# A decoder layer with routed experts: the table of routed tiles in two parts, an earlier register load, and the last additions on DVE

### What is the reference?

```python
def _L0_attn_ref(x, Uq, Vq, bq, Uk, Vk, bk, Uv, Vv, bv):      # 8 heads of 16, low-rank q, k, v
    ...
    scores = jnp.einsum('bqhd,bkhd->bhqk', q, k) / DH ** 0.5
    attn = jax.nn.softmax(scores, axis=-1)
    out = jnp.einsum('bhqk,bkhd->bqhd', attn, v)
    return out.reshape(b_, s_, D)

def _L0_xattn_ref(queries, keys, values, ...):                # 16 heads of 8, 64 context rows
    ...
    out = jnp.einsum('bhqk,bkhd->bqhd', probs, v)
    return out @ Wo + bo

def _L0_ffn_ref(x, router_w, experts_bias, w1, w3, w2, sw1, sw3, sw2):
    D, H, E, K, S = (128, 256, 8, 2, 1)
    xf = x.reshape(-1, d)
    shared_out = ...                                          # silu(xf sw1) * (xf sw3) @ sw2
    logits = xf @ router_w.T + experts_bias
    rw, sel = jax.lax.top_k(logits, K)
    rw = jax.nn.softmax(rw.astype(jnp.float32), axis=-1).astype(x.dtype)
    cw = (jax.nn.one_hot(sel, E, dtype=x.dtype) * rw[..., None]).sum(axis=1)
    g = jnp.einsum('td,edh->teh', xf, w1)
    u = jnp.einsum('td,edh->teh', xf, w3)
    eo = jax.nn.silu(g) * u
    moe_out = jnp.einsum('te,teh,ehd->td', cw, eo, w2)
    return (moe_out + shared_out).reshape(b, l, d)

x = _layernorm(x + _L0_attn_ref(x, ...), axis=-1)
x = _layernorm(x + _L0_xattn_ref(x, ctx_1024, ctx_1024, ...), axis=-1)
x = _layernorm(x + _L0_ffn_ref(x, ...), axis=-1)
```

### Which lines change?

- The tile table is made twice. The first part is made of the counts of batches 0 to 5: six batches put 24 times 128 rows among eight experts, so at least 24 - 7 = 17 whole tiles are full by then, and 17 are taken. The second part holds the other 22 tiles, of all batches' counts less those taken. The total stays 39. Each part is three functions, `count_tiles`, `span_tiles`, `fill_tables`, with other steps between those of the second.
- The semaphore of the scatters is split: the loads of tiles 0 to 16 wait for the scatters of six batches and 14 steps of the table, those from 17 on for all the rest.
- PE reads the expert of tile n + 1 into its register (`fetch`) right after the up matmuls of tile n, and no longer ahead of its own up matmuls.
- At the end DVE makes both additions; GpSimd makes the whole of rs and nb (`finish3`), and the chunks are of 4, 4, 4, 2 and 2 tiles in place of four of 4.
- The lists of steps of PE, DVE, ACT and GpSimd are in a new order, from the first batch on. Steps of cross-attention, routing, placing and scattering stand earlier in them. On PE `up(0)` stands behind `rank(5)`, where it stood ahead of `rank(4)`; on DVE the first table stands behind `place_rows(5)` and ahead of `make_hid(0)`.

The diff, cut to its core; of the lists only the stretches around `up(0)` and the tables are shown:

```diff
-ROUTE, RPOOL, PLACE, TABLE, N3 = 7, 3, 5, 12, 9
+ROUTE, RPOOL, PLACE = 7, 3, 5
 PAIRS = 3
 WRING = 3
 TOPK = 2
@@ -41,13 +41,18 @@
 TILES = TOPK * NT + E - 1
 PADS = E - 1
 ROWW = D + 2
-XTILES, CHUNKS = 12, 4
+XTILES = 12
+GROUP = 6
+EARLY = TOPK * QT * GROUP - (E - 1)
+LATE = TILES - EARLY
+SPANS = (EARLY, LATE)
+TABLE = (14, 16)
+CHUNKS = ((0, 4), (4, 4), (8, 4), (12, 2), (14, 2))
 FIRST = 14
-TC = NT // CHUNKS
...
@@ -288,11 +302,15 @@
                     load(w2[:], t["w2"], "loaded_v")
             load(xs[E * CAP:].rearrange("(r p) d -> p r d", p=P), blank[:, 0:1].to_broadcast([P, PADS, ROWW]), f"zeroed{B}")
 
-            sp.wait_ge(s["tables"], TABLE)
-            sp.wait_ge(s["scattered"], 16 * TOPK * NT)
-            sp.wait_ge(s[f"zeroed{B}"], 16)
             for j in range(TILES):
                 k = j % XTILES
+                if j == 0:
+                    sp.wait_ge(s["tables"], TABLE[0])
+                    sp.wait_ge(s["scattered0"], 16 * TOPK * QT * GROUP)
+                if j == EARLY:
+                    sp.wait_ge(s["tables"], TABLE[0] + TABLE[1])
+                    sp.wait_ge(s["scattered1"], 16 * TOPK * QT * (B - GROUP))
+                    sp.wait_ge(s[f"zeroed{B}"], 16)
                 if j >= XTILES:
                     sp.wait_ge(s[f"sent{k}"], 16 * (j // XTILES))
                 first = sp.value_load(rtab[0:1, j:j + 1], min_val=0, max_val=E * CAP + (PADS - 1) * P)
@@ -300,13 +318,13 @@
             for k in range(XTILES):
                 sp.wait_ge(s[f"sent{k}"], 16 * len(range(k, TILES, XTILES)))
             back = ys.rearrange("(k n p) d -> p k n d", k=TOPK, p=P)
-            for c in range(CHUNKS):
-                load(yin[:, c, 0], back[:, 0, TC * c:TC * c + TC, :], f"loaded_y0{c}")
+            for c, (i, n) in enumerate(CHUNKS):
+                load(yin[:, 0, i:i + n], back[:, 0, i:i + n, :], f"loaded_y0{c}")
             outv = t["out"].rearrange("(n p) d -> p n d", p=P)
-            for c in range(CHUNKS):
-                sp.wait_ge(s["n3_done"], TC * (c + 1))
-                load(outv[:, TC * c:TC * c + TC, :], yout[:, c], "stored")
-            sp.wait_ge(s["stored"], 16 * CHUNKS)
+            for i, n in CHUNKS:
+                sp.wait_ge(s["n3_done"], i + n)
+                load(outv[:, i:i + n, :], yout[:, i:i + n], "stored")
+            sp.wait_ge(s["stored"], 16 * len(CHUNKS))
 
 
         @block.tensor
@@ -558,6 +576,11 @@
 
             expert = {}
 
+            def fetch(n):
+                j = n - SHARED
+                pe.wait_ge(s["tables"], TABLE[0] + (TABLE[1] if j >= EARLY else 0))
+                expert[n] = pe.eng.value_load(etab[0:1, j:j + 1], min_val=0, max_val=E)
+
             def turn(j):
                 pe.wait_ge(s[f"loaded_t{j % XTILES}"], 16 * (j // XTILES + 1))
                 if j < 2:
@@ -576,8 +599,6 @@
                     e = slice(E, E + 1)
                 else:
                     pe.wait_ge(s["w_split"], NE)
-                    pe.wait_ge(s["tables"], TABLE)
-                    expert[n] = pe.eng.value_load(etab[0:1, j:j + 1], min_val=0, max_val=E)
                     pe.wait_ge(s["xl_done"], j + 1)
                     xh, xl = xth[:, j % 2], xtl[:, j % 2]
                     e = bass.ds(expert[n], 1)
@@ -615,38 +636,40 @@
                            w2[:, e, c].rearrange("p a d -> p (a d)"), start=c == 0, stop=c == CH - 1)
                 m.then_inc(s["down_ready"], 1)
 
...
-            turn_att2(5); router(4); turn_max2(7); values2(6); project_out(5); score_unit2(7); heads2(6); up(0)
-            rank(4); turn_att2(6); up(1); project_out(6); turn_x2(5); turn_hid(0); turn_hid(1); up(2); up(3)
-            values2(7); router(5); down(0); down(1); heads2(7); turn_hid(2); turn_hid(3); rank(5); turn_att2(7); up(4)
-            up(5); project_out(7); turn_x2(6); down(2); down(3); turn_hid(4); up(6); router(6); turn_hid(5); down(4)
...
+            max_unit2(6); project_q2(7); max_unit2(7); turn_x2(5); turn_max2(6); router(5); score_unit2(6); rank(5)
+            turn_max2(7); values2(6); score_unit2(7); heads2(6); up(0); up(1); turn_att2(6); values2(7)
+            project_out(6); turn_hid(0); heads2(7); turn_hid(1); up(2); up(3); turn_att2(7); down(0); project_out(7)
+            turn_x2(6); down(1); turn_hid(2); turn_hid(3); up(4); router(6); down(2); down(3); up(5); rank(6)
...
             for n in range(FIRST, SHARED + TILES + 2):
                 if SHARED <= n + 2 < SHARED + TILES:
                     turn(n + 2 - SHARED)
                 if n < SHARED + TILES:
                     up(n)
+                if SHARED <= n + 1 < SHARED + TILES:
+                    fetch(n + 1)
                 if n - 1 < SHARED + TILES:
...
-                            .then_inc(s["scattered"], 16)
+                            .then_inc(s["scattered0" if b < GROUP else "scattered1"], 16)
...
-            def rstd3(c):
-                pool.wait_ge(s["n3_stat"], N3 * (c + 1))
-                pool.wait_ge(s["n3_done"], TC * (c - 1))
-                rstd("rstd3", c, mv3[:, c % 2], ve3[:, c % 2], rs3[:, c % 2])
-
-            def add_first(c):
-                pool.wait_ge(s[f"loaded_y0{c}"], 16)
-                pool.wait_ge(s["acc_done"], SHARED)
-                g.tensor_tensor(acc[:, TC * c:TC * c + TC, :], acc[:, TC * c:TC * c + TC, :], yin[:, c, 0], ALU.add)\
-                    .then_inc(s["y_added"], 1)
+            def finish3(c):
+                i, n = CHUNKS[c]
+                tiles = slice(i, i + n)
+                pool.wait_ge(s["n3_stat"], n3_stats(c + 1))
+                st = Steps(pool, "rstd3", 4 * c)
+                st.inc(g.tensor_scalar(nb3[:, tiles], mv3[:, tiles, 0], -1.0, None, ALU.mult))
+                st.then(g.tensor_scalar(ve3[:, tiles], mv3[:, tiles, 1], EPS, None, ALU.add))
+                st.then(g.tensor_tensor(rs3[:, tiles], ve3[:, tiles], neghalf[:, 0:n], ALU.pow))
+                st.inc(g.tensor_tensor(nb3[:, tiles], nb3[:, tiles], rs3[:, tiles], ALU.mult))
 
...
-            add_first(0)
-            for c in range(CHUNKS):
-                if c + 1 < CHUNKS:
-                    add_first(c + 1)
-                rstd3(c)
+            for c in range(len(CHUNKS)):
...
-                act.wait_ge(s["shift3"], c + 1)
-                for i in range(TC):
-                    a_(yout[:, c, i, :], acc[:, TC * c + i, :], ACT.Identity, bias=nb3[:, c % 2, i:i + 1],
-                       scale=rs3[:, c % 2, i:i + 1]).then_inc(s["n3_done"], 1)
...
-            for c in range(CHUNKS):
-                nc.scalar.dma_start(yin[:, c, 1], back[:, 1, TC * c:TC * c + TC, :]).then_inc(s[f"loaded_y1{c}"], 16)
-            for c in range(CHUNKS):
+            for c, (i, n) in enumerate(CHUNKS):
+                nc.scalar.dma_start(yin[:, 1, i:i + n], back[:, 1, i:i + n, :]).then_inc(s[f"loaded_y1{c}"], 16)
+            for c in range(len(CHUNKS)):
                 apply3(c)
 
...
-            def tables():
-                dve.wait_ge(s["placed"], PLACE * B)
-                st = Steps(dve, "tables")
-
-                def const(c, n):
-                    return consts[0:1, c:c + n]
-
-                st.then(v.tensor_tensor(count[:], carry[0:1, B], const(C_BASE, E), ALU.subtract))
-                st.then(v.tensor_tensor(over[:], count[:].unsqueeze(2).to_broadcast([1, E, 16]),
-                                        const(C_THR, 16).unsqueeze(1).to_broadcast([1, E, 16]), ALU.is_gt))
-                st.then(v.tensor_reduce(ntile[:], over[:], AX_X, ALU.add))
-                st.inc(v.tensor_scalar(jump[:], ntile[:], -float(P), float(CAP), ALU.mult, ALU.add))
-                st.then(v.tensor_tensor(upto[:], ntile[:].unsqueeze(1).to_broadcast([1, E, E]),
+            def const(c, n):
+                return consts[0:1, c:c + n]
+
+            def count_tiles(w):
+                dve.wait_ge(s["placed"], PLACE * (B if w else GROUP))
+                st = Steps(dve, "tables", w * TABLE[0])
+                st.then(v.tensor_tensor(count[w][:], carry[0:1, B if w else GROUP], const(C_BASE, E), ALU.subtract))
+                st.then(v.tensor_tensor(over[w], count[w][:].unsqueeze(2).to_broadcast([1, E, 16]),
+                                        const(C_THR if w else C_THR + 1, 16).unsqueeze(1).to_broadcast([1, E, 16]),
+                                        ALU.is_gt if w else ALU.is_ge))
+                st.then(v.tensor_reduce(ntile[w][:], over[w], AX_X, ALU.add))
+                if w:
+                    st.inc(v.tensor_tensor(left[:], ntile[w][:], used[:, 0:E], ALU.subtract))
+                    st.then(v.tensor_tensor(step[:], used[:, 1:E + 1], used[:, 0:E], ALU.subtract))
+                    st.then(v.tensor_tensor(step[:], step[:], left[:], ALU.subtract))
+
+            def span_tiles(w):
+                st = Steps(dve, "tables", TABLE[0] + 6 if w else 3)
+                st.wait()
```

(131 more changed lines are left out.)

137 lines of the change are left out of this document (60 added, 77 removed).

### What does the profiler show before the change?

How to read it: one execution, slowest core, us unless ns; L and a number is a source line. 1 busy time by engine, 2 the same in 40 slices (tenths; PEclk the granted TensorE clock), 3 DMA queues, 4 the chain that set the end, 5 groups by cost and what they waited for, 6 DMA issues and landing times.

```text
span 318.6 us, 6692 instructions
## 1 busy us (share of the span) xinstructions
PE 240.2 (75%) x2252; PEld 159.5 (50%) x2252; DVE 194.2 (61%) x606; ACT 146.1 (46%) x321; POOL 128.7 (40%) x180
## 2 busy tenths in 40 slices
PE   0976957789899797888877798569999999995000
PEld 0644333445546453555445576356776777764000
DVE  3494673666668599777645588855455554552290
ACT  1305545646555635467445743102454554542044
POOL 5003652202122025634761367630454555556391
PEclk9996879999999999999999999979999999998555
DMA  7699999500000000100100001012222232200833
GB/s 184 152 283 301 337 321 307 131 2 1 2 2 2 1 2 18 44 10 2 45 25 2 8 28 34 33 42 62 67 67 82 57 83 67 66 31 15 211 87 99
DMA packets 28496, 26.39 MB, mean 83 GB/s; under 512 B 3482, under 2 KB 25247, under 8 KB 28336
## 3 DMA queue, kind: packets, MB, share of 16 engines
q1 hardware_dynamic: 24080, 20.69, 23.7%
q0 software_dynamic: 2272, 4.24, 4.1%
q10 hardware_dynamic: 2112, 1.05, 1.3%
HBM read 11.70 MB, written 14.72 MB: 83 GB/s over the span
## 4 chain that ended last, share of the span: by engine, by line
PE 50%; DVE 15%; POOL 11%; issue 10%; ACT 8%; DMA 5%; SPq 0%; ACTq 0%; POOLq 0%; DVEq 0%
PE ps_pair L587 12%; POOL xs L736 8%; PE ps_pair L614 6%; DVE mx L998 4%; PE ps_pair L407 4%; PE ps_misc L420 4%; PE ps_pair L596 3%; ACT probs L815 3%; PE ps_pair L381 3%; PE ps_pair L475 2%; PE ps_pair L496 2%; PE ps_misc L511 2%; PE ps_misc L363 2%; PE ps_pair L404 2%; PE ps_misc L566 1%
## 5 line engine op out<-in xcount | busy, mean ns | idle before, releaser
L742 POOL DMA_INDIRECT ys<-probs,xT x39 | 38.3, 982 | 45.4 <-ACT probs L888 37.9
L998 DVE TENSOR_REDUCE mx<-ps_pair 128x4 f32<-128x1024 f32 x32 | 38.1, 1215 | 18.1 <-PE ps_pair L381 17.9
L815 ACT ACTIVATE probs<-ps_pair 128x1024 f32<-128x1024 f32 x32 | 31.6, 1023 | 15.4 <-PE ps_pair L407 15.4
L736 POOL DMA_INDIRECT xs<-xrow,row x32 | 31.6, 988 | 17.1 <-issue 7.8
L614 PE MATMUL ps_pair<-w 128*128 (+1 forms) x220 | 34.6, 283 | 0.5 <-DVE xres L1167 0.3
L1149 DVE TENSOR_TENSOR x2Tl<-ps_misc,x2Th 128x128 fp32r<-128x128 f32 x39 | 11.4, 292 | 35.1 <-ACT x2Th L782 34.1
L782 ACT ACTIVATE x2Th<-ps_misc 128x128 fp32r<-128x128 f32 (+1 forms) x47 | 13.9, 296 | 36.8 <-PE ps_pair L587 36.8
L587 PE MATMUL ps_pair<-w13l,x2Th 128*128 (+1 forms) x55 | 26.9, 490 | 4.7 <-issue 3.8
L614 PEld LDWEIGHTS ps_pair<-w 128*128 128x128 f32 x220 | 29.6, 196 | 1.6 <-DVE w L1160 0.8
L881 ACT ACTIVATE w<-ps_pair 128x256 f32<-128x256 f32 x55 | 20.8, 379 | 14.8 <-PE ps_pair L587 14.7
L596 PE MATMUL ps_pair<-consts,w 128*128 128x128 f32 x110 | 21.6, 282 | 6.6 <-DVE w L1155 6.0
(11 more groups left out here) (150 smaller groups left out, 488.7 us busy)
## 6 DMA issues: line engine op xcount, KB each, us to landing
xs<-bd SPq DMA_DIRECT2D x8, 1040.0 KB, 14.8
xT<-xs SPq DMA_DIRECT2D x39, 65.0 KB, 1.8
xrow<-in_w SPq DMA_DIRECT2D x6, 256.0 KB, 5.3
w<-in_w SPq DMA_DIRECT2D x1, 1152.0 KB, 12.7
xT<-in_xT SPq DMA_DIRECT2D x8, 128.0 KB, 4.2
probs<-ys SPq DMA_DIRECT2D x4, 256.0 KB, 5.9
probs<-ys ACTq DMA_DIRECT2D x4, 256.0 KB, 6.5
out<-xT SPq DMA_DIRECT2D x4, 256.0 KB, 2.3
```

Source lines behind the costliest of these rows:

```text
L736: g.indirect_dma_start(xs[:, :], bass.IndirectOffsetOnAxis(row[:, b, k, qt:qt + 1], 0), xrow[:, b, k, qt, :], None)\
L742: g.indirect_dma_start(ys[:, :], bass.IndirectOffsetOnAxis(xt[:, k, D:D + 1].bitcast(I32), 0), yt[:, k], None, bounds_check=TOPK * B * S - ...
L815: a_(probs1[:, kt, 2 * z:2 * z + 2].rearrange("p s h q -> p (s h q)"), ps_pair[place["sc", b, kt][z]][:], ACT.Exp, scale=SCALE1).then_inc( ...
L998: v.tensor_reduce(mx1[:, b % RING, qt, 2 * z:2 * z + 2].rearrange("p s h -> p (s h)"), ps_pair[place["mx", b, qt][z]][:].rearrange("p (h k ...
```

### What were the times without the change?

| | |
|---|---|
| time, median of three | 324.41 us (319.61 to 327.67) |
| the profiled execution | 320.5 us, span 318.6 us |
| busy: PE, DVE, ACT, POOL | 240.2 us (75%), 194.2 (61%), 146.1 (46%), 128.7 (40%) |
| chain that ended last, by engine | PE 50%, DVE 15%, POOL 11%, issue 10%, ACT 8%, DMA 5% |
| PE busy in 180 to 190, 190 to 200, 200 to 210, 210 to 220 us | 8.03, 9.19, 5.52, 7.34 us |
| granted TensorE clock in the same stretches | 1.00, 1.00, 0.88, 0.95 |
| DVE busy in the same stretches | 6.91, 8.40, 8.57, 4.61 us |
| tile table on DVE, first operation to last | 203.53 to 207.51 us |
| last matmul; last send issued | 291.7 us; 293.30 us |

### What did the forecast say?

The prediction took PE as the engine that everything hangs on. Its terms, 6.5 - 2.5 + 1.5 + 1 = 6.5 us off the median of 324.41 us, were given as 317.5 us, range 310 to 324.

### Faster or slower?

Change in run time: -2.3%.

The changed kernel took 313.47 us (median of 10 runs, 312.57 to 316.53), the one before 323.05 us (median of 10 runs, 319.61 to 327.67). The ratio is 0.9766, 95% interval 0.9715 to 0.9818: faster by 2.3%; the interval runs from 1.8 to 2.9%, so it leaves open whether the gain is above 2%. The profiled execution took 314.73 us, its span 312.8 us, against 318.6 us before. The execution profiled before was one of the quicker ones of a kernel that spreads over 8 us, so the two spans differ by 5.8 us where the medians differ by 9.6 us.

The account below looks back on a forecast made before the run.

Parts of the forecast that it names:

- The register load: Routed stage: PE's earlier load of each tile's expert into its register was taken to give back 1.5 us.
- The cap: Routed stage: PE busy 9.54 of 10 us, so the earlier load can give back at most 3.2 us.
- The hole at the handover from the shared to the routed tiles: Between up matmuls of tiles 11 and 16: of a 7.6 us hole, some 6.5 us were to go.
- its price: Two tables on DVE instead of one, and shared tiles starting after batch 5 is placed: 2.5 us back on the path.
- The end: End of the kernel: nearly the same DVE stop with a shorter last chunk behind it, 1 us less.
- The part on DVE: At the end: DVE starts earlier, makes the four first additions itself and stops at nearly the same point, 311.08 us.
- A slowdown to 328 us: Attention stage loses its filler, waits for DVE's two tables: hole's gain eaten, some 4 us added; slower by over 2%: 0.12.

### Why was the prediction right in its time and wrong in its sum?

The main cause of the measured outcome is the place of the register load. In the kernel before, PE read the expert of a routed tile from SBUF into a register right ahead of that tile's up matmuls, and its weight loads stood still for 0.31 us a tile on average (8.0 us idle over 26 weight loads). The load itself takes PE's sequencer 0.30 us, before and after. Moved behind the up matmuls of the tile before, it runs beside those matmuls, and the routed stage (first to last routed up matmuls, 38 steps of a tile) falls from 68.76 to 59.94 us, 1.81 to 1.58 us a tile. With that one move alone the kernel before took 313.48 us, ratio 0.9754 (0.9650 to 0.9859), as good as the whole change (313.47 us, 0.9766, 0.9715 to 0.9818); with the move alone undone in the changed kernel the time was 323.01 us, ratio 1.0027 (0.9981 to 1.0073). Doubled in its old place, the load made a tile 0.31 us longer; left out of the changed kernel altogether, it made the stage only 0.7 us shorter. The granted clock was 1.00 in the routed stage of all these traces.

Step by step:

- **The time, right by luck.** 317.5 us with a range of 310 to 324 was forecast, a gain of 6.5 us (324.41 less 6.5 is 317.9, not 317.5); the median is 313.47 us, 9.6 us less than the 323.05 us of the kernel before. The gain came from another part of the sum than the one it was put down to: the register load gave about 7 us more than its term, the handover 4 us less and the end 2.4 us less, and these errors largely cancelled.
- **The register load, wrong by a factor of six.** It was given 1.5 us and capped at 3.2 us, because PE was shown busy 9.54 of 10 us in the routed stage and so only 0.46 us in 10 seemed to be free. It gave 8.6 to 9.1 us, by the four pairs of traces that differ in the place of the load alone or, in one, in the rest of the change too. The cap was the step that failed: the busy time of matmuls does not show the waits of the weight loads. In the trace of the kernel before a transpose starts at 247.59 us and is shown for 0.27 us, up to 247.86, and the next matmul starts at 247.93, so hardly a gap is seen; but the weight load of that matmul had waited 0.30 us. The row of the weight loads, 8.0 us idle over 26 of them, was there to be read: 0.31 us times 38 tiles gives 11.7 us as the upper bound, of which 8.6 to 9.1 came. Probably the rest went into other waits that show up at 1.58 us a tile: in 48 us of the stage the idle time ahead of the weight loads of the hidden layer's transposes is 8.5 us over 60 loads, mostly for DVE, where it was 4.3 us over 54. The Trainium skill warns of this reading: its page "Perfetto Trace Analysis", section "Identifying the Most-Contended Engine", says that matmul busy time is no good measure of how much is left, because matmuls are pipelined, and that the busy share of the weight loads is one. By that rule, this case's trace agrees: from 230 to 278 us weight loads were busy 34.63 us of 48 (72%) before and 37.90 us (79%) after, while the matmuls read 94% and 100%.
- **The hole at the handover from the shared to the routed tiles, mis-sized: its price.** 6.5 us of it were to go and 2.5 us to come back, because there are two tables and the shared tiles start later: 4 us net. The hole did shrink: in place of one stall of 4.43 us and 1.92 us for a load, PE waits 3.24 us in three pieces, and between the first shared and the first routed up matmuls it is idle 4.78 us in place of 10.01. But the first routed tile starts at 220.81 us, not earlier than the 219.15 us of before. The shared tiles had been the filler of the attention stage; they now start at 188.02 us in place of 177.70 us, and ahead of them, from 60 us on, PE is idle 21.25 us in place of 16.07. So 5.2 us went and 5.2 us came back. That the attention stage would lose its filler is what the prediction named as the way to a slower kernel; in the sum it stood at 2.5 us and took all of the gain. With the register load put back, all the rest of the change measured 1.0027. With the steps in the order of the kernel before and all else as in the changed kernel it took 313.62 us, ratio 0.9729 (0.9642 to 0.9815): the reordering buys nothing that can be measured.
- **The end, wrong in its sign.** 1 us less was forecast, because DVE was to stop at about the same point with a shorter last chunk behind it. From the last routed up matmuls to the end of the span it takes 32.05 us in place of 30.69; every profile with the new end shows 32.0 to 32.1 us, every one with the old end 30.5 to 30.7. The part on DVE was right: its last aggregation ends 23.15 us behind the start of the last routed up matmuls, where it was 23.17. But the kernel ends with GpSimd, 6.1 us behind its last operation in all eight profiles. That operation ended 1.43 us behind DVE's stop and now ends 2.82 us behind it, 1.4 us later, as much as the end grew: GpSimd now makes the whole of the scale and shift of each chunk, four operations, and those of the last chunk start 1.2 us behind DVE's stop, when those of the chunk before are done. No run changed the end alone, so this is read from the traces and not tried out.

A slowdown to 328 us, by an attention stage that loses its filler and waits for two tables, was named as the strongest way to the other side. It did not come: the lost filler only evened out what the hole gave back, and the early register load took 9 us off.

### What carries over to other kernels?

A register load on PE right ahead of the matmuls that need it was paid in every turn of the loop; issued one turn earlier, behind a group of long matmuls, it cost next to nothing. To find it, read the idle time of the weight loads and not that of the matmuls: here the idle time put down to "issue" ahead of one group of weight loads was work of the sequencer that nothing hid, and the line of the register load showed that work. And before a hole is priced, ask what filled the stage ahead of it: pulling work forward took 5.2 us out of this one and put as much into another ahead of it. And ask which engine the end of the program waits for: here it was GpSimd and not the engine with the most work.

### What did the runs show of the hardware that was not expected?

- A register load by PE ahead of a weight load holds the weight path up by 0.31 us on average; two in a row by 0.64 us (0.56 to 0.81). They do not share a wait. Behind three up matmuls, whose last two start 0.31 and 0.54 us after the first, 39 of them cost 0.7 us at most. The load has rows of its own on PE's sequencer, TENSOR_LOAD (median 301 ns), FUSED_REGOPS (151 ns) and SEQ_ASSERT (18 ns), which neither the page of the profile nor its groups of matmuls and weight loads show. The Trainium skill, page "Perfetto Trace Analysis", section "Sequencer Loop", says that a sequencer pushes engine instructions into a queue but starts control instructions itself. If the register load counts as such a control instruction, the engine goes on meanwhile only as long as its queue lasts; by that, the trace agrees in both places: a gap of 0.31 us ahead of the up weight load where the load stood right in front of it, none where it stood behind the up matmuls.
- The kernel ends 6.1 us behind GpSimd's last operation. SyncE's last wait is put down to PE's sequencer (PEq), 1.7 us in the kernel before and 3.1 us in each kernel with the new end, but PE had been done for over 20 us. What ran that long is the DRAIN on GpSimd's queue. The kernel before, the wait, PE's and GpSimd's DRAIN (ns, start), and GpSimd's last operation:

```profile
SPq L56 <- PEq L56: 1.7, 1, 1.7
...
L56 PEldq DRAIN  x1: 608/608/608, 291.1 to 291.1; - x1
L56 POOLq DRAIN  x1: 6968/6968/6968, 311.4 to 311.4; - x1
...
311.48 1.03 POOL L692 TENSOR_TENSOR rs<-ve,neghalf 128x4 f32<-128x4 f32 x1
```

and the changed kernel:

```profile
SPq L61 <- PEq L61: 3.1, 1, 3.1
...
L61 PEldq DRAIN  x1: 608/608/608, 283.9 to 283.9; - x1
L61 POOLq DRAIN  x1: 6130/6130/6130, 306.5 to 306.5; - x1
...
306.52 0.20 POOL L777 TENSOR_TENSOR bd<-bd 128x2 f32<-128x2 f32 x1
```

GpSimd's DRAIN ends at 318.4 us of 318.6 and at 312.6 us of 312.8, in both kernels 5.9 us behind its last operation, while PE's was over at 291.7 and 284.5 us. In the other six profiles the span ends 6.1 us behind that operation too. Why it takes that long no run here shows.
